# x transposed loaded in two transfers of 512 KB instead of four of 256 KB, in a graph layer and attention kernel

## The chip, the cores and the metric

The kernel runs on one Trainium2 chip, on all eight cores. Each core takes one of the eight batches, with all of the weights and the whole adjacency matrix, and no core waits for another inside the kernel. The metric is the device time of the slowest core in microseconds (us).

## The reference, cut to what matters

Two layers are computed on x, which has the shape (8, 1024, 256), in float32. The first is the one whose start the change touches:

```
q, k, v = x @ Wq.T, x @ Wk.T, x @ Wv.T          # layer 0, per batch
rel = adj.T * (q @ k.T)                         # 1024 x 1024
rel = rel / norm(rel, axis=2)
x = layernorm(x + rel @ v)
q, k, v = x @ Wq1 + bq, x @ Wk1 + bk, x @ Wv1 + bv   # layer 1, 8 heads of 32
attn = softmax(q @ k.T / sqrt(32) + (1 - adj) * -1e9)
x = layernorm(x + (attn @ v) @ Wo + bo)
```

## The kernel before, in words

One program runs per core. It is written out by hand: each engine has its own list of instructions, and semaphores tie the lists together. TensorE's list is a fixed order of jobs, and nothing is planned at run time.

**Inputs of the first layer.** Besides x, the host hands over x transposed (256 x 1024). It lies in SBUF as `xTin`, 128 partitions by two chunks `c` of 1024 columns. The columns are handled in four pairs of tiles, p = 0 to 3, each of 256 columns. The two layer-0 weights Wq and Wk are multiplied first (`setup`, line 655: 8 matmuls), so that rel needs a single product with x, called A0 here. TensorE then computes G = A0 applied to x transposed, for the first 512 columns in two pieces of 256 columns (`project_g(0)`, line 678: 24 matmuls), the four value jobs `values0(0..3)` (line 695: 12 matmuls each), and then the eight rel tiles (line 642), which multiply G with tiles of x transposed.

**Splitting.** Each float32 operand is used as a high and a low part. ScalarE copies the high part (`high_xT(p)`, line 1000, two instructions for a pair; line 1005 for A0; line 1008 for Wv), VectorE subtracts it for the low part (`low_xT(p)`, line 1161; line 1166 for A0; line 1170 for Wv). Piece 0 of G needs pair 0 of x transposed, piece 1 needs pair 1; `values0(p)` needs pair p and Wv.

**The order on ScalarE at the start** is fixed: `high_xT(0)`, A0's high part, `high_xT(1)`, Wv's high part, `high_xT(2)`, `high_xT(3)`. Each of them holds back those behind it. So A0's high part, and with it the first matmul of G, starts after pair 0 has landed and been copied, however early `setup` has ended.

**The queue of loads.** All of these loads are issued by SyncE, in its program order, on one DMA queue. The order is Wq, Wk, x transposed pairs 0 and 1; a wait for Wq and Wk; Wv and pair 2; a wait for pair 0; pair 3; a wait for pair 1; the three layer-1 weights (line 450); then the adjacency matrix in halves of columns, four transfers of 1 MB (line 456), with biases and x between. A pair is 256 rows of 1 KB: 128 partitions by two chunks.

**Before the first product** TensorE multiplies an identity with itself (line 648, `WARM` = 7), and twice more between `setup` and G (`rewarm`, line 662).

Of the kernel before, what the change touches and what calls it, by code (L numbers as in the profile page):

```python
# [32 lines left out]
P = 128  # L33
C = D // P
T = N // P
HALF = 512
# [30 lines left out]
PAIRS = T // 2  # L67
# [44 lines left out]
def done(name):  # L112

    return INDEX[name] + 1
# [70 lines left out]
def build(nc, x, xt, adj, wq0, wk0, wv0, wq1, bq1, wk1, bk1, wv1, bv1, wo1, bo1, out):  # L185
    with ExitStack() as ctx:
# [3 lines left out]
        def sem(name):  # L190
            return ctx.enter_context(nc.semaphore(name))
# [3 lines left out]
        def overlay(size, *sets):  # L195

            found = []
            for one in sets:
                with ExitStack() as place:
                    for name, shape, dt in one:  # L200
                        found.append(place.enter_context(nc.sbuf_tensor(name, shape, dt)))
            sb(sets[0][0][0] + "_place", [P, size])
            return found
# [22 lines left out]
        x1, xTin = overlay(T * D, [("x1", [P, T, D], F32)], [("xTin", [P, C, N], F32)])  # L226
# [17 lines left out]


        pt, nr, rel, xT, v0l, k1, G, _, x1Tb = overlay(
            2 * HPG * T * GQ + (NRING - 1) * N,
            [("pt", [P, 2, HPG, T, GQ], F32), ("nr", [P, NRING - 1, N], F32)],
# [57 lines left out]

        mask_ready = sem("mask_ready")
        x_in = sem("x_in")
        xT_in = [sem(f"xT_in{p}") for p in range(PAIRS)]

        xT_high = sem("xT_high")
        xT_low = sem("xT_low")
# [68 lines left out]
        xTv = xt.rearrange("(c p) n -> p c n", p=P)  # L381
# [13 lines left out]
        def load_k(sp, hg, cols, inc, rows=None):  # L395

            for j in range(HPG):
                for r in rows or range(HPG if hg else PARTS):
                    sp.dma_start((KS1 if hg else KS0)[r * HD:(r + 1) * HD, j, cols],
                                 (k1 if hg else k0)[j * HD:(j + 1) * HD, r % 2, cols]).then_inc(ks_in[hg][j], inc)  # L400

        def load_q(sp, g):

            _, hg, q0, _, _ = unit(g * UPG)
            for j in range(HPG):
                for r, src in enumerate((qhi, qhi, qlo)):
                    sp.dma_start(QS[r * HD:(r + 1) * HD, g % 2, j, :],
                                 src[j * HD:(j + 1) * HD, hg, q0:q0 + GQ]).then_inc(qs_in[g % 2][j], 16)
# [5 lines left out]
        def raw_home(name):  # L414

            _, h, w = name
            hg, q = divmod(w, 2)
            cols = slice(h * HALF, (h + 1) * HALF)
            t = T // 2 + 2 * (RAW.index(name) % 2)
            raw = xs[:, t:t + 2].rearrange("p t d -> p (t d)")  # L420
            return (raw, qhi[:, hg, cols], qlo[:, hg, cols]) if q else (raw, k1[:, 0, cols], k1[:, 1, cols])

        def load_first_q(sp):

            for j in range(HPG):
                for r, src in enumerate((qhi, qhi, qlo)):
                    sp.dma_start(QS[r * HD:(r + 1) * HD, :, j, :],
                                 src[j * HD:(j + 1) * HD, 0, 0:2 * GQ].rearrange("p (g q) -> p g q", g=2)) \
                      .then_inc(qs_in[0][j], 16)

        @block.sync
        def _(sp):

            def load_xT(p):

                cols = slice(2 * p * P, 2 * (p + 1) * P)
                sp.dma_start(xTin[:, :, cols], xTv[:, :, cols]).then_inc(xT_in[p], 16)

            for w, src in enumerate((wq0, wk0)):
                sp.dma_start(w0[:, w], src.rearrange("(p c) e -> p c e", c=C)).then_inc(w0_in, 16)  # L440
            load_xT(0)
            load_xT(1)
            sp.wait_ge(w0_in, 16 * 2)
            sp.dma_start(w0[:, 2], wview(wv0)).then_inc(wv0_in, 16)
            load_xT(2)
            sp.wait_ge(xT_in[0], 16)
            load_xT(3)
            sp.wait_ge(xT_in[1], 16)
            for w, src in enumerate((wq1, wk1, wv1)):
                sp.dma_start(w1in[:, w], wview(src)).then_inc(w1_in, 16)  # L450

            for h in range(2):
                cols = slice(h * HALF, (h + 1) * HALF)
                for k in range(ADJ):
                    tiles = slice(k * T // ADJ, (k + 1) * T // ADJ)
                    sp.dma_start(negmask[:, tiles, cols], adjv[:, tiles, cols]).then_inc(adj_in[h][k], 16)
                if h == 0:
                    for dst, src in ((bqc, bq1), (bkc, bk1)):
                        for c in range(C):
                            sp.dma_start(dst[:, c:c + 1], src[c * P:(c + 1) * P].rearrange("(p a) -> p a", a=1)) \  # L460
                              .then_inc(b1_in, 16)
                    sp.dma_start(xs[:], xv).then_inc(x_in, 16)
            sp.dma_start(wo[:], wview(wo1)).then_inc(wo_in, 16)
            for dst, src in ((bvb, bv1), (bob, bo1)):
                sp.dma_start(dst[:], row(src).to_broadcast([P, D])).then_inc(wo_in, 16)
            first, second = slice(0, HALF), slice(HALF, N)

            sp.wait_ge(drained, 1 + done(("qk", 0, 0)))
            sp.wait_ge(stacks_ready, 2)
            load_k(sp, 0, first, 16)  # L470
            sp.wait_ge(drained, 1 + done(("qk", 0, 1)))
            load_first_q(sp)

            sp.wait_ge(drained, 1 + done(("qk", 1, 0)))
            load_k(sp, 0, second, 16, (0, 1))

            sp.wait_ge(drained, 1 + done(("qk", 0, 2)))
            sp.wait_ge(cut_p, 1)
            load_k(sp, 1, slice(0, N), 32)

            for g in range(2, GROUPS):


                sp.wait_ge(scores, 1 + (g - 1) * UPG)
                if g == GROUPS // HG:
                    sp.wait_ge(cut_p, len(RAW))
                load_q(sp, g)


            for n, (first, end) in enumerate(OUT_TILES):  # L490
                sp.wait_ge(*((y_pool, POOL_TILES[first]) if first in POOL_TILES else (y_ready, OUR_TILES[n])))
                sp.dma_start(ov[:, first:end], x1[:, first:end]).then_inc(out_done, 16)
            sp.wait_ge(out_done, 16 * len(OUT_TILES))
# [488 lines left out]
        def _(act):  # L982
# [12 lines left out]
            def high_xT(p):  # L995

                cols = slice(2 * p * P, 2 * (p + 1) * P)
                act.wait_ge(xT_in[p], 16)
                for c in range(C):
                    act.activation(xT[:, 0, c, cols], xTin[:, c, cols], ACT.Copy).then_inc(xT_high, 1)  # L1000


            high_xT(0)
            act.wait_ge(setup_pe, 1)
            act.activation(A0[:, 0], PS[:, SUMS:SUMS + C, 0:D], ACT.Copy).then_inc(setup_high, 1)
            high_xT(1)
            act.wait_ge(wv0_in, 16)
            act.activation(wv0T[:, 0], w0[:, 2], ACT.Copy).then_inc(wv0_high, 1)
            high_xT(2)
            high_xT(3)  # L1010
            def high_v0(h):
# [423 lines left out]
```

## Time and profile before

| | us |
|---|---|
| median of 3 runs | 228.94 |
| lowest and highest run | 228.87, 245.91 |
| the profiled execution, its own time | 230.29 |
| span of its slowest core (core 5) | 228.2 |
| spans of the eight cores | 225.2 to 228.2 |
| TensorE busy on core 5 | 219.8 (96%) |
| VectorE, ScalarE, GpSimd busy | 174.8, 156.8, 77.5 |

The time of an execution is what the metric counts; the span runs from the first to the last instruction of a core in the trace, and the profiled execution was 2.1 us longer than its longest span. In the rows, PE is TensorE's matmuls, PEld its weight loads, DVE is VectorE, ACT is ScalarE, POOL is GpSimd, SPq is SyncE's queue of instructions. L678 is line 678 of the kernel before. In the trace the transferred weights are written to `pt`, in whose place they lie at the start.

### The profile page before, as it was taken

The page shows a single profiled execution, that of the slowest core. Times are in us where ns is not written, and L with a number is a line of the kernel's source. Part 1 is how long each engine was busy: PE and PEld are TensorE (multiplying, and loading weights), DVE is VectorE, ACT ScalarE, POOL GpSimd, SP SyncE. Part 2 cuts the span into 40 slices and gives each one's busy share as a digit, 9 for nine tenths or more (in the row PEclk, how much of TensorE's full clock was granted, in tenths as well). Part 3 has the DMA queues.
Part 4 walks back from the last instruction along what each step waited for, and adds up shares of the span by engine and source line. Part 5 has one row for each costly group of instructions (what it writes and reads, how often), then busy time and mean ns, then how long its engine had stood idle before and what let it go on. Part 6 is the DMA issues. An engine that isn't in the chain of part 4 may idle for free.

```text
span 228.2 us, 4802 instructions; the slowest of 8 cores (225.2 to 228.2 us)
## 1 busy us (share of the span) xinstructions
PE 219.8 (96%) x1804; PEld 174.1 (76%) x1804; DVE 174.8 (77%) x320; ACT 156.8 (69%) x279; POOL 77.5 (34%) x97
## 2 busy tenths in 40 slices
PE   6999999999999999999999999999999999999991
PEld 5798889988999888786677676767677677666780
DVE  0287992588716768999798898898897997986864
ACT  2454895058830419999979889889889888876600
POOL 8100582178512905036032121220310320570352
PEclk9999999999999999999999999999999999999999
DMA  5898990000044241961110110100101100010012
GB/s 131 216 255 273 279 297 27 0 1 0 3 108 102 70 115 40 212 153 50 46 37 0 37 36 8 52 12 19 54 3 28 44 0 3 0 46 3 3 46 93
DMA packets 14214, 16.56 MB, mean 73 GB/s; under 512 B 2928, under 2 KB 10608, under 8 KB 14192
## 3 DMA queue, kind: packets, MB, share of 16 engines
q1 hardware_dynamic: 14000, 16.00, 25.9%
q10 hardware_dynamic: 192, 0.26, 0.4%
q8 instruction: 14, 0.23, 0.4%
q14 instruction: 8, 0.07, 0.1%
HBM read 8.39 MB, written 1.05 MB: 41 GB/s over the span
## 4 chain that ended last, share of the span: by engine, by line
PE 87%; ACT 5%; DMA 3%; DVE 2%; issue 1%; SPq 0%; POOLq 0%; POOL 0%; DVEq 0%
PE PS L855 25%; PE PS L642 23%; PE PS L871 12%; PE PS L820 12%; PE PS L759 3%; PE PS L678 3%; PE PS L695 2%; ACT nr L1091 2%; DMA pt<-in_L_gnn_Wk 2%; PE PS L891 2%; PE PS L655 2%; ACT pt L1123 1%; PE PS L905 1%; DMA KS<-k 1%; PE PS L742 1%; PE PS L720 1%
## 5 line engine op out<-in xcount | busy, mean ns | idle before, releaser
L1297 DVE CUSTOM_DVE_ANT_0 nr<-PS,negmask 128x1024 f32<-128x1024 f32 x48 | 57.6, 1220 | 8.1 <-PE PS L820 7.3
L1091 ACT ACTIVATE nr<-nr,least 128x1024 f32<-128x1024 f32 x48 | 55.1, 1148 | 4.9 <-DVE least L1297 4.8
L855 PEld LDWEIGHTS PS<-ident,nr 128*128 128x128 f32 x384 | 41.5, 141 | 14.9 <-issue 11.3
L855 PE MATMUL PS<-ident,nr 128*128 128x128 f32 x384 | 50.7, 279 | 0.9 <-ACT nr L1091 0.5
L1123 ACT ACTIVATE pt<-PS 128x512 f32<-128x512 f32 x64 | 38.1, 596 | 15.5 <-PE PS L855 15.2
L1384 DVE COPY pt<-PS 128x512 f32<-128x512 f32 x56 | 38.5, 691 | 4.9 <-PE PS L855 4.8
L820 PE MATMUL PS<-KS,QS 128*128 128x512 f32 x128 | 39.3, 419 | 0.2
L575 POOL TENSOR_TENSOR rrow<-rowsum,minus 128x8 f32<-128x8 f32 (+1 forms) x8 | 12.5, 1562 | 59.9 <-ACT xs L1091 59.9
L871 PE MATMUL PS<-pt,vs 128*32 128x256 f32 x448 | 30.2, 385 | 0.0
L820 PEld LDWEIGHTS PS<-KS,QS 128*128 128x128 f32 x128 | 21.2, 189 | 3.5 <-DVE least L1297 0.9
L642 PE MATMUL PS<-v0h,rel 128*128 128x256 f32 x128 | 23.8, 284 | 0.0
L871 PEld LDWEIGHTS PS<-pt,vs 128*32 128x32 f32 x448 | 11.6, 109 | 15.0 <-issue 10.0
L642 PE MATMUL PS<-G,xT 128*128 128x512 f32 x96 | 22.5, 391 | 0.0
L1030 ACT ACTIVATE rel<-PS 128x512 fp32r<-128x512 f32 x16 | 9.7, 604 | 16.3 <-DVE PS L1203 15.8
L642 PEld LDWEIGHTS PS<-G,xT 128*128 128x128 f32 x96 | 17.8, 188 | 3.6
L642 PEld LDWEIGHTS PS<-v0h,rel 128*128 128x128 f32 x128 | 20.2, 191 | 0.1
L1297 DVE CUSTOM_DVE_ANT_0 xs<-PS,negmask 128x1024 f32<-128x1024 f32 x16 | 19.5, 1218 | 0.0
L1091 ACT ACTIVATE xs<-xs,least 128x1024 f32<-128x1024 f32 x16 | 18.4, 1151 | 0.4 <-DVE least L1297 0.4
L642 PE MATMUL PS<-v0l,rel 128*128 128x256 f32 x64 | 18.1, 283 | 0.0
L855 PE MATMUL PS<-ident,xs 128*128 128x128 f32 x128 | 17.4, 278 | 0.0
L526 POOL TENSOR_TENSOR QO<-QO,sq 128x512 f32<-128x512 f32 x12 | 15.6, 1296 | 3.1 <-ACT sq L1034 1.7
L855 PEld LDWEIGHTS PS<-ident,xs 128*128 128x128 f32 x128 | 14.0, 141 | 1.8 <-issue 0.6
(121 smaller groups left out, 308.1 us busy)
## 6 DMA issues: line engine op xcount, KB each, us to landing
negmask<-in_adj SPq DMA_DIRECT2D x4, 1024.0 KB, 14.2
KS<-k SPq DMA_DIRECT2D x16, 128.0 KB
QS<-QO SPq DMA_DIRECT2D x48, 32.0 KB, 1.9
KS<-k SPq DMA_DIRECT2D x20, 64.0 KB, 2.0
xTin<-in_xT SPq DMA_DIRECT2D x4, 256.0 KB, 5.2
xs<-in_x SPq DMA_DIRECT2D x1, 1024.0 KB, 13.1
QS<-qlo SPq DMA_DIRECT2D x24, 32.0 KB, 1.9
out<-x SPq DMA_DIRECT2D x3, 256.0 KB, 2.2
```

Of the source, the lines that this page charges most:

```text
L526: pool.tensor_tensor(sums, sq[:, (i - 1) % SQ] if m == 1 else sums, sq[:, i % SQ], ALU.add) \
L575: pool.tensor_tensor(rrow[:, cols], rowsum[:, units], minus[:, cols], ALU.pow).then_inc(rrow_ready, 1)
L642: last = mm(to, stationary(r), moving(k), start=first and n == 0, stop=final and n == 2)
L678: last = mm(to[m][:, p * width:(p + 1) * width], A0[:, r, c, m * P:(m + 1) * P], xT[:, k, c, cols], start=(k == c == r == 0), stop=(k == 1 ...
L820: last = mm(PS[:, 2 * (u % 2) + h], QS[:, g % 2, j, qi * P:(qi + 1) * P].bitcast(F32R), (KS1 if hg else KS0)[:, j, h * HALF:(h + 1) * HALF ...
L855: last = nc.tensor.transpose(PS[:, to, i * P:(i + 1) * P], ring[u % NRING][:, t * P:(t + 1) * P], ident[:])
L871: last = mm(PS[j * HD:(j + 1) * HD, SUMS, 0:GQ], vs[:, t, h * HD:(h + 1) * HD], pt[:, g % 2, j, t, :], start=(t == 0), stop=(t == T - 1))
L1030: act.activation(rel[:, 0, m, :], PS[:, bank(("rel", h, m))], ACT.Copy).then_inc(high, 1)
L1091: act.activation(ring[u % NRING], ring[u % NRING], ACT.Exp, bias=least[:, u:u + 1], scale=-1.0, accum_out=rowsum[:, u:u + 1]).then_inc(pro ...
L1123: act.activation(pt[:, g % 2, j, 0:TH, qi * P:(qi + 1) * P], PS[:, piece_bank(("a", u))].rearrange("p (t q) -> p t q", q=P), ACT.Copy) \
L1297: v.tensor_tensor_reduce(out=ring[u % NRING], in0=PS[:, k:k + 2].rearrange("p k n -> p (k n)"), in1=negmask[:, q0 // P + qi], scale=1.0, s ...
L1384: v.tensor_copy(pt[:, g % 2, j, TH:T, qi * P:(qi + 1) * P], PS[:, piece_bank(("b", u))].rearrange("p (t q) -> p t q", q=P)).then_inc(pt_b, 1)
```

## The change

x transposed comes in two transfers, each of a half of the columns (512 columns, 512 KB, 256 rows of 2 KB). The first is issued where pairs 0 and 1 were; the second stands behind Wv, where pair 2 was, and pair 3's place and one wait are gone. The layer-1 weights wait for the first half, where they waited for pair 1. ScalarE's copies keep their size and order; pairs 0 and 1 now wait for the first half, pairs 2 and 3 for the second.

```
-        xT_in = [sem(f"xT_in{p}") for p in range(PAIRS)]
+        xT_in = [sem(f"xT_in{h}") for h in range(2)]
...
-            def load_xT(p):
-                cols = slice(2 * p * P, 2 * (p + 1) * P)
-                sp.dma_start(xTin[:, :, cols], xTv[:, :, cols]).then_inc(xT_in[p], 16)
+            def load_xT(h):
+                cols = slice(h * HALF, (h + 1) * HALF)
+                sp.dma_start(xTin[:, :, cols], xTv[:, :, cols]).then_inc(xT_in[h], 16)
...
             load_xT(0)
-            load_xT(1)
             sp.wait_ge(w0_in, 16 * 2)
             sp.dma_start(w0[:, 2], wview(wv0)).then_inc(wv0_in, 16)
-            load_xT(2)
+            load_xT(1)
             sp.wait_ge(xT_in[0], 16)
-            load_xT(3)
-            sp.wait_ge(xT_in[1], 16)
             for w, src in enumerate((wq1, wk1, wv1)):
...
             def high_xT(p):
                 cols = slice(2 * p * P, 2 * (p + 1) * P)
-                act.wait_ge(xT_in[p], 16)
+                act.wait_ge(xT_in[2 * p // PAIRS], 16)
```

## Rows read from the trace of the kernel before

**Rows 1.** The page of core 5: its head, and the chain's shares by engine

```profile
span 228.2 us, 4802 instructions; the slowest of 8 cores (225.2 to 228.2 us)
...
PE 87%; ACT 5%; DMA 3%; DVE 2%; issue 1%; SPq 0%; POOLq 0%; POOL 0%; DVEq 0%
```

**Rows 2.** Span and clock by core: microseconds, mean granted TensorE clock

```profile
core 0: 226.5 us, clock 0.996
...
core 3: 227.0 us, clock 0.995
core 4: 225.2 us, clock 0.995
core 5: 228.2 us, clock 1.000
core 6: 227.1 us, clock 1.000
```

**Rows 3.** Chain up to 16 us, cores 0, 3, 4, 5, 6: start, us, what

```profile
8.47 3.45 PE PS L678 x24
...
8.92 3.47 PE PS L678 x24
...
7.23 3.46 PE PS L678 x24
...
9.99 3.46 PE PS L678 x24
...
9.14 3.45 PE PS L678 x24
```

**Rows 4.** Core 6, timeline 4 to 20 us: start, us, engine, line, operation [idle before]

```profile
5.46 2.70 SPq L437 DMA_DIRECT2D xTin<-in_xT  x2
...
7.79 0.72 ACT L1000 ACTIVATE xT<-xTin 128x256 fp32r<-128x256 f32 x2 [5.65 <-DMA xTin<-in_xT]
...
9.14 3.45 PE L678 MATMUL PS<-xT,A 128*128 128x256 f32 x24 [1.50 <-ACT A L1005]
...
12.43 5.76 PE L695 MATMUL PS<-wv0T,xT 128*128 128x256 f32 x48
...
13.36 0.73 ACT L1000 ACTIVATE xT<-xTin 128x256 fp32r<-128x256 f32 x2 [2.46 <-DMA xTin<-in_xT]
```

**Rows 5.** SyncE's first layer-1 weight issue, timelines of cores 0, 3, 4, 5, 6

```profile
7.98 0.37 SPq L450 DMA_DIRECT2D pt<-in_L_gnn_Wq  x1
...
8.51 0.37 SPq L450 DMA_DIRECT2D pt<-in_L_gnn_Wq  x1
...
6.38 0.37 SPq L450 DMA_DIRECT2D pt<-in_L_gnn_Wq  x1
...
7.81 0.37 SPq L450 DMA_DIRECT2D pt<-in_L_gnn_Wq  x1
...
8.71 0.37 SPq L450 DMA_DIRECT2D pt<-in_L_gnn_Wq  x1
```

**Rows 6.** Timelines of cores 3 (first), 4 and 5 (last three): copies, setup matmuls

```profile
7.57 0.72 ACT L1000 ACTIVATE xT<-xTin 128x256 fp32r<-128x256 f32 x2 [5.43 <-DMA xTin<-in_xT]
...
4.56 1.89 PE L655 MATMUL PS<-pt 128*128 128x256 f32 x8
...
5.42 3.78 PE L655 MATMUL PS<-pt 128*128 128x256 f32 x8 [0.55 <-DMA pt<-in_L_gnn_Wk]
6.74 0.72 ACT L1000 ACTIVATE xT<-xTin 128x256 fp32r<-128x256 f32 x2 [4.60 <-DMA xTin<-in_xT]
...
9.24 0.60 ACT L1005 ACTIVATE A<-PS 128x512 fp32r<-128x512 f32 x1 [1.78 <-PE PS L655]
```

**Rows 7.** Core 5, two stretches: 1 KB rows, then 2 KB rows; last figure GB/s

```profile
9.00:12.00 3.00, 2.98 (x19) 2.54 (x18) 2.13 (x6) 2.57 (x7) 0.00 (x0) 1.00 0.93 253
...
16.00:19.00 3.00, 3.00 (x28) 3.00 (x27) 1.52 (x4) 1.56 (x3) 0.00 (x0) 1.00 1.00 329
```

**Rows 8.** Core 5, timeline 12 to 40 us: first rel tiles masked, G's second half

```profile
22.45 1.30 DVE L1203 TENSOR_TENSOR PS<-PS,negmask 128x512 f32<-128x512 f32 x2 [0.65 <-DMA negmask<-in_adj]
...
27.96 0.68 DVE L1153 TENSOR_TENSOR rel<-PS,rel 128x512 fp32r<-128x512 f32 x1
...
29.83 2.96 PE L678 MATMUL PS<-xT,A 128*128 128x512 f32 x12
```

## The prediction

> **What bounds the kernel now.** I read the page of the slowest core first. TensorE is busy for 96% of the span and makes up 87% of the chain of waits [rows 1]. So a change of loads can matter in two ways only: through the moment at which TensorE's unbroken work begins, or by starving it later. The next view is the list of cores, beside the chain of each core over its first 16 us. The first matmul of G (line 678) starts at 8.47, 8.92, 7.23, 9.99 and 9.14 us on cores 0, 3, 4, 5 and 6 [rows 3], and their spans are 226.5, 227.0, 225.2, 228.2 and 227.1 us [rows 2]. Span less start is 218.0, 218.1, 218.0, 218.2 and 218.0. That is the main reading: a late start of G is paid in full at the end, an early one is kept in full, and nothing after it differs between the cores. The spread of 3 us between the cores is the spread of their starts. The time is therefore the latest start of G among the cores, plus 218.1, plus the 2.1 us by which the profiled execution's 230.29 exceeds its span of 228.2.
>
> What sets the start differs by core. On core 6 it is the load. ScalarE sat idle for 5.65 us until pair 0 of x transposed landed at 7.79; two copies and A0's high part then took until the first matmul at 9.14, which is 1.35 us, and TensorE stood idle for 1.50 us [rows 4]. Core 3 is the same kind, with pair 0 at 7.57 [rows 6] and G at 8.92, again 1.35 us. On core 5 it is TensorE's own `setup`: pair 0 landed at 6.74, but the 8 matmuls of line 655 took 3.78 us, and A0's high part waited for them until 9.24 [rows 6]. Core 4 did the same 8 matmuls in 1.89 us, exactly half. So core 5 ran them at the lower of the clock's two levels, 1.2 GHz, and core 4 at 2.4 GHz; core 5 had idled for 0.55 us before them. The granted clock of the rows stands at 1.00 on both cores there, so the durations decide here.
>
> The profiled execution is 1.35 us above the median of 228.94. Without core 5 its slowest core would be core 6 with 227.1 + 2.1 = 229.2, near the median. I take core 5's slow `setup` for something that the median runs have not had in full, and count from core 6. By the median, its slowest core starts G at 228.94 - 2.1 - 218.1 = 8.7 us.
>
> **The first half of x transposed.** Pairs 0 and 1 become one transfer with one completion, so ScalarE's very first copy now waits for the data of pair 1 too, and A0's high part stands behind that copy. When did pair 1 land? SyncE waited for it before the first layer-1 weight, so that issue marks it: 7.98, 8.51, 6.38, 7.81 and 8.71 us on cores 0, 3, 4, 5 and 6 [rows 5]. The bytes ahead in the queue are the same as before (Wq, Wk, 512 KB). If the half lands when pair 1 did, G starts 1.35 us later: at 9.33, 9.86, 7.73 and 10.06 on cores 0, 3, 4 and 6. Core 5 stays at 9.99, since 7.81 + 0.72 of copies is 8.53, ahead of the end of `setup`. Cores 3 and 6 lose 0.94 and 0.92 us.
>
> **Longer rows.** The trace has no 2 KB rows of x transposed. The nearest are the adjacency's, which moved at 329 GB/s on core 5 from 16 to 19 us, against 253 GB/s for rows of 1 KB from 9 to 12 us [rows 7]. For 512 KB this is 1.59 us against 2.07, so at most 0.48 us earlier; at the other end, the stretches differ in what the other cores ask of memory at the time, and the gain is nothing, or a loss of the same 0.48. I take 0.15, nearer to nothing, because a quiet stretch explains much of the 329. The Trainium skill, DMA: Bandwidth & Descriptors, section Specifications, puts the least transfer for line rate at 512 B, which speaks against this part of the change: 1 KB rows would be long enough already. By that the gain would be 0 and the forecast 0.15 higher; the two stretches differ by 76 GB/s, which neither confirms nor refutes it.
>
> **Issues and waits on SyncE.** Two of four issues of x transposed go, out of a queue that spends 0.37 us on an issue of weights [rows 5]; they lay beside the transfers, so 0. The wait for pair 1 and the wait for pair 0 become one wait for the half, which comes at pair 1's time. So the three layer-1 weights, the adjacency, the biases and x, all queued behind it, are issued at their old times within the ±0.48 above. Wv keeps its place; it is needed first at 12.43 on core 6 [rows 4], and more time for it is given, not less: 0.
>
> **The second half.** It is issued right behind Wv, at 5.46 on core 6, with pair 3's part no longer held until 7.79 [rows 4]. ScalarE copies pairs 2 and 3 when it lands. On core 6 pair 3's copies ran at 13.36, the latest shown. `values0(2)` begins half way through the value jobs, 12.43 + 2.88 = 15.3 [rows 4], and `values0(3)` at 16.8, all later still if G starts later. Landing by 13.36 leaves 1.9 us less the copies; cost 0. If that cover were gone TensorE would wait between values jobs, microsecond for microsecond. That the last 256 KB are asked for 2.3 us sooner can crowd other cores whose first half is still on its way: 0 to 0.7 us (0.7 is what lies between core 6's landing and core 0's [rows 5], as a measure of how far traffic shifts one), and I take 0.05.
>
> **Later work.** The first adjacency quarter lands on core 5 with VectorE waiting 0.65 us at 22.45, while TensorE goes on; G's second half starts at 29.83, and the fourth rel tile, which frees the last of its banks, is drained at 27.96 + 0.68 = 28.64 [rows 8]. That leaves 1.2 us, and a later G widens it. Cost 0.
>
> **Sum.** 0.92 - 0.15 + 0.05 = 0.8 us. Against the profiled execution: core 6 gives 227.1 + 0.8 + 2.1 = 230.0, and core 5 would hide it at 230.3, unchanged. Against the median: 228.94 + 0.8 = 229.7.
>
> **The rivals.** *Not slower.* The half lands near the time of pair 0, or the slowest core is one whose `setup` runs late, like core 5, in most executions. For it: core 5 is the slowest core of the only trace, and the half's gain from longer rows could be 0.48. Against it: 1.35 us lie between the trace and the median, which core 5's case would not leave. With 0.92 - 0.48 and half of the rest covered, the time is 228.9 to 229.3. Chance 0.30.
>
> *Crowding.* The second halves of the quick cores come whole and early (core 4 has its weights, and issues, by 4.56 [rows 6], 4 us ahead of core 6's landing) and delay the slow cores' first half by up to 0.7: 229.7 + 0.7 = 230.4. Chance 0.09.
>
> *The clock.* TensorE now stands idle between `setup` and G for 1.50 + 0.92 = 2.4 us on core 6. Idle of 1.50 us was followed by matmuls at full pace [rows 4], but 0.55 us on core 5, before the clock had risen, went with 8 matmuls at half pace [rows 6]. If G's two pieces ran at 1.2 GHz, they would take about 2.96 us more, by the row of the same columns at full level in 12 matmuls of 512 columns [rows 8]: 229.7 + 3.0 = 232.7, slower by 1.6%. It passes 2%, which is 233.5, if the value jobs' first 0.8 us are caught too, and with all of their 5.76 us it is 238.4. It decides once one core of eight is caught. Chance 0.05 for G alone and 0.02 beyond. The Trainium skill, TensorE: Matmul & The Clock Gate, Part 1, says that an idle array falls back to the lower level; by that rule the same idle stretch would give the 232.7 here. The trace agrees that a low level exists and costs double; it does not show a fall after 1.5 us.
>
> *Better than 2%* would need 4.6 us off a start that is at 8.7: no core has it below 7.2. Chance 0.01.
>
> **How the numbers follow.** The forecast, the first half at pair 1's time, has 0.53: 229.7, its own range 229.2 to 230.2. Not slower 0.30, crowding 0.09, clock 0.07, better 0.01. The range goes down to 228.8 for the second case, up to 230.6 for the third, and leaves out the clock, the gain and a little of each end. About 2% is what a measurement of this kernel can tell from no change; within it lie forecast, the first two rivals and the lesser clock case, 0.97; slower 0.02, faster 0.01.
>
> **What would show it.** In the changed kernel's trace, ScalarE's first copy should start at 7.5 to 8.8 us on the late cores, the first layer-1 weight issue within 0.1 us of it, and G 1.35 us later; TensorE's idle time before G, charged to A0's high part, should be there on nearly all cores. Span less start of G should stay at 218.1. The 48 value matmuls should still take 5.8 us. Wrong would be a first copy at 6.7 on the late cores (the transfer is quicker than I think), a start of G with 24 matmuls well above 3.5 us (the clock), or span less start off by more than 0.3 (something late in the second half or the adjacency).

## The result

The changed kernel is slower by half a per cent. Its 16 runs have a median of 230.9 us against 230.11 us for 16 of the kernel before; the ratio is 1.0048, with a 95% interval of 1.0025 to 1.0070. Both medians include executions that the ratios and all counts below leave out, four of the kernel before at 245.7 to 246.2 us, which are of a slow state of the chip, and two of the changed kernel at 233.4 and 234.93 us; the counted runs alone have medians of 229.04 and 230.42 and means of 229.46 and 230.47. Run again beside the experiments, the changed kernel gave 1.0086 (1.0057 to 1.0114). Taken at their middles, the two ratios are losses of 1.1 and 2.0 us; their intervals overlap from 1.0057 to 1.0070.

The kernel before was not where three runs had put it. Its times come in two groups, 228.86 to 229.10 (7 runs) and 230.08 to 230.40 (5 runs). Of the first three runs two lay in the lower group and none in the upper; the third took 245.91.

The profiled execution of the changed kernel took 232.52 us. Its cores, with span and granted clock:

```profile
core 0: 226.8 us, clock 0.998
core 1: 227.4 us, clock 1.000
...
core 3: 226.8 us, clock 0.995
core 4: 230.7 us, clock 0.990
core 5: 226.2 us, clock 0.996
core 6: 226.8 us, clock 0.994
```

Seven cores lie at 226.0 to 227.4 us, inside the 225.2 to 228.2 of [rows 1]. One core, 4, makes the time. The chain of core 4 up to 30 us (start, us, what) shows why; it answers to [rows 3]:

```profile
1.64 8.56 DMA xTin<-in_xT
...
10.22 0.72 ACT xT L997 x2
10.94 0.49 ACT A L1002
...
11.57 4.47 PE PS L675 x24
16.04 5.65 PE PS L692 x48
```

The first half of x transposed, issued at 1.64, was on its way for 8.56 us. G (now line 675) started at 11.57, and its 24 matmuls took 4.47 us, against 3.45 to 3.47 in [rows 3]. So two things went wrong on this core: a landing at 10.2 us, and a slow G behind it. The second stands in a table of stretches of core 4, to be read in its last three columns (granted clock, DMA share, GB/s); the two figures after the stretch's length are TensorE's busy time and instructions:

```profile
6.00:7.00 1.00, 0.90 (x7) 0.65 (x5) 0.00 (x0) 0.00 (x0) 0.67 (x1) 1.00 0.87 173
7.00:8.00 1.00, 0.00 (x0) 0.00 (x0) 0.00 (x0) 0.00 (x0) 0.00 (x0) 1.00 0.96 227
8.00:9.00 1.00, 0.00 (x0) 0.00 (x0) 0.00 (x0) 0.00 (x0) 0.00 (x0) 1.00 0.95 367
9.00:10.00 1.00, 0.00 (x0) 0.00 (x0) 0.00 (x0) 0.00 (x0) 0.00 (x0) 1.00 0.24 92
10.00:11.00 1.00, 0.00 (x0) 0.00 (x0) 0.00 (x0) 0.78 (x3) 0.00 (x0) 1.00 0.07 25
11.00:12.00 1.00, 0.43 (x2) 0.47 (x3) 0.55 (x1) 1.00 (x4) 0.00 (x0) 0.63 0.45 89
12.00:13.00 1.00, 1.00 (x7) 1.00 (x7) 1.00 (x4) 1.00 (x4) 0.00 (x0) 0.50 0.83 252
13.00:14.00 1.00, 1.00 (x6) 1.00 (x6) 1.00 (x3) 0.78 (x3) 0.00 (x0) 0.50 0.99 341
```

TensorE had nothing to do for 4.67 us after its setup. The granted clock then fell to 0.50 (1.2 GHz) just as G began. Span less start of G is 230.7 - 11.57 = 219.1 here, 1.0 us more than the 218.1 of the kernel before. The bytes kept coming meanwhile, at 227 and 367 GB/s from 7 to 9 us, with Wv and the second half queued behind. From 1 to 10 us this core moved some 1.79 MB (0.86 of it in the four rows from 6 us on), nearly all of the 1.84 MB that it had asked for by then (Wq, Wk, Wv and both halves). So the core was not short of bandwidth as a whole; it waited for the last parts of the first half, while almost everything queued behind them had come. The Trainium skill, DMA: Bandwidth & Descriptors, section Why a DMA increments its semaphore by 16 and not by 1, says that a transfer is spread over up to 16 engines that finish independently, and that only the full count means that all of it has landed. One lagging engine would look like this, and a DMA share of 0.07 from 10 to 11 us is about one engine's of 16; that is an argument from a share, and the rows do not name an engine.

An ordinary core with a late landing, core 1 (its chain up to 16 us), keeps the arithmetic of the prediction: 7.95 + 1.35 = 9.30, and 227.4 - 9.30 = 218.1.

```profile
7.95 0.72 ACT xT L997 x2
...
9.30 3.45 PE PS L675 x24
```

### The profile page after: what moved, and what is told of

The parts are those of the page before. It is cut to its first block, busy times and chain, and to the rows that moved or that the text cites. A ratio compares the mean times of both kernels' runs of the same rounds, so it can differ in the third digit from the quotient of the medians.

```text
span 230.7 us, 4800 instructions; the slowest of 8 cores (226.0 to 230.7 us)
## 1 busy us (share of the span) xinstructions
PE 218.3 (95%) x1804; PEld 173.7 (75%) x1804; DVE 174.3 (76%) x320; ACT 156.5 (68%) x279; POOL 77.5 (34%) x97
## 4 chain that ended last, share of the span: by engine, by line
PE 87%; ACT 5%; DMA 4%; DVE 2%; issue 1%; SPq 0%; POOLq 0%; POOL 0%; DVEq 0%
PE PS L852 25%; PE PS L639 24%; PE PS L868 12%; PE PS L817 12%; DMA xTin<-in_xT 4%; PE PS L756 4%; PE PS L675 3%; PE PS L692 2%; ACT nr L1088 2%; PE PS L888 2%; ACT pt L1120 1%; PE PS L902 1%; PE PS L739 1%; PE PS L717 1%; DVE x L1240 1%
```

## The experiments

All ratios are to the kernel before, run in between on the same chip, and carry 95% intervals. Theory A: G may start only when the whole first half has landed, the slowest of eight cores sets the time, and the change makes every core wait for the later landing.

**The changed kernel again** (no edit).

> The changed kernel once more, beside the three variants, so that all stand against the same runs of the kernel before. Theory A (G may start only when the whole first half has landed, and the slowest of eight cores sets the time): ratio 1.004 to 1.008, its slowest core's G start 9.0 us or later with ScalarE's first copy right behind a landing, in most runs. Theory B (the first ratio was a chance mix of executions): within 0.2% of the kernel before.

Measured: 1.0086 (1.0057 to 1.0114). Theory B, a chance mix, falls. In the profiled execution the slowest core, 6, made its first copy at 8.88 and started G at 10.22, with span less start 219.4: a late landing and a fallen clock again, behind an idle of only 1.87 us.

```profile
10.22 3.99 PE L675 MATMUL PS<-xT,A 128*128 128x256 f32 x18 [1.87 <-ACT A L1002]
```

**Only the first half in one transfer.**

```
-            load_xT(0)
-            load_xT(1)
+            sp.dma_start(xTin[:, :, 0:HALF], xTv[:, :, 0:HALF]).then_inc(xT_in[0], 16)
...
             load_xT(3)
-            sp.wait_ge(xT_in[1], 16)
```

> Only the first half comes in one transfer of 512 KB; the second half comes in two pairs of 256 KB, the last of them held until the first half has landed. Theory A: the same loss as the full change, ratio 1.004 to 1.008. Rival, crowding (the second half asked for whole and early delays other cores' first half): most of the loss goes, ratio 1.000 to 1.003.

Measured: 1.0064 (1.0040 to 1.0089). The loss of the full change is there. (The edit to ScalarE's waits that goes with it is left out above: pairs 0 and 1 wait for `xT_in[0]`.) One core of its profile, 5, also shows another late landing that the prediction had costed at nothing: Wv was 7.98 us on its way, and after G the value jobs waited for it (chain up to 60 us). Its span was 228.7 for a start of G at 8.80.

```profile
4.68 7.98 DMA pt<-in_L_gnn_Wv
...
12.69 0.64 ACT wv0T L1006
...
14.09 5.63 PE PS L693 x46
```

**Only the second half in one transfer.**

```
             load_xT(0)
             load_xT(1)
...
-            load_xT(2)
-            sp.wait_ge(xT_in[0], 16)
-            load_xT(3)
+            sp.dma_start(xTin[:, :, HALF:N], xTv[:, :, HALF:N]).then_inc(xT_in[2], 16)
             sp.wait_ge(xT_in[1], 16)
...
-                act.wait_ge(xT_in[p], 16)
+                act.wait_ge(xT_in[min(p, 2)], 16)
```

> Pairs 0 and 1 stay two transfers; only the second half comes in one transfer behind Wv. Theory A: no loss, ratio 0.998 to 1.002, because nothing before the value jobs waits for it. Rival, crowding: the loss of the full change, ratio 1.004 to 1.008, with pair 0 landing later than 7.8 us on the slowest cores.

Measured: 0.9998 (0.9974 to 1.0022). No loss, and the rival of crowding falls: a whole second half asked for early does not delay the other cores by enough to be seen.

**Only the wait.** ScalarE's first copy waits for pairs 0 and 1; all transfers as before.

```
             def high_xT(p):
                 act.wait_ge(xT_in[p], 16)
+                if p == 0:
+                    act.wait_ge(xT_in[1], 16)
```

> The four transfers of the kernel before, in their order and with rows of 1 KB; the one edit is that ScalarE's first copy waits for pair 1 too. Theory A: the same loss as the full change or somewhat more, since the longer rows are missing, ratio 1.004 to 1.010. Rival, the large transfer itself is what comes late now and then (as on the core whose half landed at 10.2 us): ratio 1.000 to 1.003 and no landing above 9 us in the profile.

Measured: 1.0108 (1.0074 to 1.0141), above both measurements of the changed kernel, though its interval overlaps that of the second. The timeline of core 3 says what was added unasked:

```profile
8.15 1.28 ACT L1002 ACT_TABLE_LOAD   x1 [8.15 <-DMA xTin<-in_xT]
9.44 0.72 ACT L1002 ACTIVATE xT<-xTin 128x256 fp32r<-128x256 f32 x2
...
10.79 3.45 PE L678 MATMUL PS<-xT,A 128*128 128x256 f32 x17 [3.40 <-ACT A L1007]
```

With two waits ahead of the first copy, the load of ScalarE's function table ran only behind the landing of pair 1, at 8.15 us, where SyncE's first layer-1 weight issue stands at 8.09; in the changed kernel it ran in the idle start, at 0.87 us on core 4. G follows the landing by 1.28 + 1.35 us. The run measures the wait and 1.28 us more on such cores, so it was made again with a copy of one column ahead of all waits:

```
+            act.wait_ge(consts, 6)
+            act.activation(early[:], ones[:], ACT.Copy)
+            act.wait_ge(xT_in[1], 16)
             high_xT(0)
```

> The wait for pair 1 alone again. In the first form of it the trace showed ScalarE's table load of 1.28 us between the landing and the first copy, so its 1.011 is the wait and that load together. Here a copy of one column ahead of all waits draws the table load to the start; the four transfers are as before. Theory A (the wait for the later landing is the cost, and the longer rows give a little of it back): ratio 1.004 to 1.009, first copy within 0.1 us of pair 1's landing. Rival (the table load was most of the 1.011, and the single transfer is what costs in the changed kernel): ratio below 1.003.

Measured: 1.0043 (1.0017 to 1.0069). On core 4 SyncE and ScalarE now leave the same landing together, and G follows 1.35 us behind:

```profile
8.41 0.37 SPq L451 DMA_DIRECT2D pt<-in_L_gnn_Wq  x1
8.42 0.72 ACT L1001 ACTIVATE xT<-xTin 128x256 fp32r<-128x256 f32 x2 [6.07 <-DMA xTin<-in_xT]
...
9.77 3.48 PE L679 MATMUL PS<-xT,A 128*128 128x256 f32 x24 [2.36 <-ACT A L1009]
```

So the wait alone, with rows of 1 KB and four transfers, costs as much as the first measurement of the change. Whether the single large transfer adds something of its own stays open: 1.0043 lies below 1.0064 and 1.0086, but the intervals overlap.

**The changed kernel with more products to keep the clock up.**

```
-REWARM = 2
+REWARM = 6
```

> The changed kernel with six instead of two identity products between setup and G (12 records of about 0.12 us instead of 4, some 1 us more). Theory C (part of the loss is the clock, which falls on the cores that idle longest: 1.0 us of the profiled execution's slowest core): the granted clock stays at 1.00 behind G's start on cores that idle up to 3 us, span less G's start comes back to 218.1, ratio to the kernel before lower by 0.002 to 0.004 than the changed kernel's 1.0048 and 1.0086. Rival (only landings count): unchanged, 1.005 to 1.009; or up to 0.7 us worse where setup sets the start, since the products stand ahead of G.

Measured: 1.0052 (1.0025 to 1.0079). This does not decide it. In the profiled execution no core fell: core 7 started G at 9.72 after 1.74 us of idle, in 3.46 us. But over its eleven runs 11 spans lie above 228.5, and four of them still have a granted clock below 0.993 (in the changed kernel's runs it is 16 of 19). On cores set by setup G came later: on core 5 setup ended at 7.93 and G began at 9.03, 1.1 us behind instead of 0.8.

**Pair 0's high part copied by VectorE**, in the kernel before and in the changed one, so that A0's high part no longer stands behind it on ScalarE.

```
-            high_xT(0)
             act.wait_ge(setup_pe, 1)
...
+            act.wait_ge(xT_high, C)
             high_xT(1)
...
+            dve.wait_ge(xT_in[0], 16)
+            for c in range(C):
+                v.tensor_copy(xT[:, 0, c, 0:2 * P], xTin[:, c, 0:2 * P]).then_inc(xT_high, 1)
             dve.wait_ge(setup_high, 1)
```

> The kernel before with pair 0's high part copied by VectorE, which is idle then, so that A0's high part does not stand behind it on ScalarE. On cores set by the landing G should start some 0.8 us after it instead of 1.35; on cores set by setup nothing changes. If landings set the slowest core half of the time: ratio 0.997 to 1.000. Rival (setup sets it almost always): 0.999 to 1.001.

> The changed kernel with the same edit. Theory A says that the landing of the first half sets its slowest core nearly always, so the whole 0.5 us or so comes back: ratio to the kernel before 1.002 to 1.006, about 0.0025 under the changed kernel's own 1.0048 and 1.0086. Rival (the slowest core is set elsewhere): no difference from those two.

Measured: 1.0003 (0.9985 to 1.0021) on the kernel before, 1.0018 (0.9997 to 1.0039) on the changed one. The same edit gives nothing on the kernel before, and the changed kernel with it stands at 1.0018, a little lower than expected. That is clear of the 1.0086, but its interval overlaps that of the 1.0048. On core 6 of the changed kernel with the edit, the copy follows a late landing at 9.27 and G starts 0.55 us later, not 1.35 (timeline):

```profile
9.27 0.49 DVE L1164 CAST xT<-xTin 128x256 fp32r<-128x256 f32 x2 [9.27 <-DMA xTin<-in_xT]
...
9.82 3.42 PE L675 MATMUL PS<-xT,A 128*128 128x256 f32 x24 [2.52 <-DVE xT L1164]
```

So the edit does not lift the wait for the half; it takes 0.8 us off what stands behind it.

The profile of the kernel before with the edit also has the case of core 5 in [rows 6] twice, on cores 1 and 7 with spans of 228.2 and 228.1. On core 1 the layer-0 weights land late, TensorE idles, and setup runs at half pace:

```profile
5.61 3.78 PE L655 MATMUL PS<-pt 128*128 128x256 f32 x8 [0.73 <-DMA pt<-in_L_gnn_Wk]
```

**A longer start, and Wk on another queue.** These four ran on another chip than the eight before them, and the changed kernel itself was not run beside them. They look for the upper group of the kernel before, and for a version that beats both.

```
-WARM = 7
+WARM = 9
```

> The kernel before with nine instead of seven identity products at the start (18 records instead of 14, 0.24 us each at 1.2 GHz, so they end near 5.6 instead of 4.67 us). It covers the wait for late layer-0 weights, behind which the clock of core 5 in the trace of before rose late and setup took 3.78 us. Theory D (that wait makes the slow group of the runs of before, 229.9 to 230.4 against 228.9 to 229.4): the slow group goes, no setup of 3.78 us that starts after 5 us, all runs at about 229.0 to 229.6, ratio 0.997 to 1.000. Rival (the clock rises as late as before and setup only starts later): ratio 1.001 to 1.004.

Measured: 0.9990 (0.9960 to 1.0019). Nine of its ten runs lie between 229.09 and 229.99, where the kernel before has 17 of 35 above 230; no `setup` in its profile is longer than 2.84 us. That fits theory D, but the interval holds 1, so the edit is not shown to be faster. One run reached 231.62 by another road: pair 0 landed at 8.53 on core 5, and the clock fell in G (timeline, then stretches).

```profile
9.88 4.52 PE L678 MATMUL PS<-xT,A 128*128 128x256 f32 x23 [2.24 <-ACT A L1005]
...
12.00:13.00 1.00, 1.00 (x7) 1.00 (x6) 1.00 (x3) 0.00 (x0) 0.00 (x0) 0.50 0.59 142
```

Core 4 of the same profile shows in one place what the four transfers are worth. Pair 1 landed at 9.84, later than on any core of [rows 5], and cost nothing: G had started on pair 0 at 9.42, and the span is 227.5. Had ScalarE's first copy waited for pair 1, G would have started at 9.84 + 1.35 = 11.2, an estimate.

```profile
8.07 0.72 ACT L1000 ACTIVATE xT<-xTin 128x256 fp32r<-128x256 f32 x2 [5.93 <-DMA xTin<-in_xT]
...
9.42 3.45 PE L678 MATMUL PS<-xT,A 128*128 128x256 f32 x24 [0.76 <-ACT A L1005]
9.84 0.37 SPq L450 DMA_DIRECT2D pt<-in_L_gnn_Wq  x1
```

It also shows that landings this late come with transfers of 256 KB too.

Next, Wk alone moves to ScalarE's queue, ahead of its first copy:

```
-            for w, src in enumerate((wq0, wk0)):
-                sp.dma_start(w0[:, w], src.rearrange("(p c) e -> p c e", c=C)).then_inc(w0_in, 16)
+            sp.dma_start(w0[:, 0], wq0.rearrange("(p c) e -> p c e", c=C)).then_inc(w0_in, 16)
...
+            act.dma_start(w0[:, 1], wk0.rearrange("(p c) e -> p c e", c=C)).then_inc(w0_in, 16)
             high_xT(0)
```

> The kernel before with Wk issued by ScalarE's queue at about 0.8 us instead of as SyncE's second load, so Wk and pairs 0 and 1 are all asked for some 0.4 us sooner. If landings of weights and pair 0 set the slowest core's start: 0.2 to 0.4 us less, ratio 0.998 to 1.000. Rival (the memory gives no more bytes in that time, or the two queues disturb each other): 1.000 to 1.003.

> The two edits together with eight products: weights land sooner and the identity products end at about 5.15 us, so TensorE hardly idles before setup. Theory D: the slow group of runs goes, ratio 0.996 to 0.999, the version that would beat both kernels. Rival: 1.000 to 1.002.

> The changed kernel with Wk on ScalarE's queue: the first half is asked for 0.4 us sooner. Theory A (its landing sets the slowest core): 0.3 to 0.4 us less than the changed kernel, ratio to the kernel before 1.003 to 1.007, still slower than the same edit on the kernel before by about 0.005. Rival (the landing is set by the whole chip's traffic): 1.005 to 1.009.

Measured: 1.0014 (0.9990 to 1.0038), 1.0001 (0.9966 to 1.0036) and 1.0017 (0.9992 to 1.0041). None is shown to beat the kernel before. Asking some 0.3 us sooner did not land the weights sooner: the mean over eight cores of SyncE's next issue, which waits for them, is 4.87 us in the first of the three and 4.85 before. On its core 1 that issue came only at 6.08 (timeline), and setup ran at half pace from 6.11, where core 5 of [rows 6] began its own at 5.42.

```profile
6.08 0.37 SPq L443 DMA_DIRECT2D pt<-in_L_gnn_Wv  x1
```

The third result speaks against theory A as it was put: it expected the changed order to be slower by about 0.005 than the order before under the same edit, and the two measure the same (1.0017 and 1.0014). None of the 96 spans of the changed order has a granted clock below 0.993. Whether that is the edit or the chip is not shown, and it stays open.

## Why the prediction was wrong

The forecast was 229.7 us, a loss of 0.8 us on 228.94, and a range up to 230.6. The median came out at 230.9, above the range. Two terms failed, the base and the first half's.

**The base.** "I take core 5's slow `setup` for something that the median runs have not had in full, and count from core 6." Setup at half pace behind late weights is no exception. Over all 93 runs of the kernel before beside the experiments, the slowest core's span is below 227.75 in 48 and from 228.0 to under 228.5 in 37, with only three in between and five above. All seven cores of the profiles with a setup of 3.78 us have spans of 228.1 to 228.7, three of them shown here (228.2 in [rows 2], 228.2 and 228.1 above), so the upper group is most likely theirs; the run with `WARM` = 9 did not settle it. The only trace at hand was one of these, and two runs of the lower group outvoted it. A typical run lies higher than 228.94 by 0.5 us in the first series (mean 229.46) and by 0.8 us beside the experiments (mean 229.78). That 230.11 + 0.8 is the measured 230.9 is luck: 230.11 is the median with the four runs at 245.7 to 246.2 us counted in. By the means, the forecast is short by some 0.5 us of base and 0.2 us of loss in the first series, and by 0.8 and 1.2 us in the second.

**The first half's term was too small, and its form wrong.** The sum put the loss at 0.8 us, 0.92 of it for the half, and it measured 1.1 and 2.0. The 0.92 was taken from one execution's two late cores and thought of as a shift of all starts. The runs show less of a shift and a tail. The median span over all cores and runs is 226.8 in the changed kernel's first series and 227.3 in its second, against 226.7 to 226.8 before. But spans above 228.5 are 19 of 184 in the changed kernel and 5 of 744 in the kernel before. With eight cores, 14 of 23 executions have at least one, against 4 of 93. The changed kernel's runs of 233.4 and 234.93 us, which are not in these counts, had cores of 231.4 and 232.9 us, so the tail is longer than counted. A mean over cores is not what the metric takes; the maximum of eight is.

**The clock stood in the sum at nothing, as a rival with 0.07, and it is in most of that tail.** Of the 19 spans above 228.5, 16 have a granted clock below 0.993; of the 5 before, none. A core's mean clock does not say where the low level stood; the two profiles do, and there it costs 1.0 and 1.3 us on top of the landing (219.1 and 219.4 less 218.1), not the 3.0 us that the prediction priced, since the low level lasted some 3.4 us where 3.0 us of loss needs it for nearly 6. Both were named as signs of being wrong: 24 matmuls of G well above 3.5 us (4.47), and span less start off by more than 0.3. The chance was low because [rows 4] showed 1.50 us of idle followed by full pace, and I carried that to 2.4 us. The profiles show idle of 1.87, 2.24 and 4.67 us with a fall and 1.90, 2.36 and 2.76 without, the last on core 7 of the first form of the wait:

```profile
10.66 3.48 PE L678 MATMUL PS<-xT,A 128*128 128x256 f32 x24 [2.76 <-ACT A L1007]
```

In that region it is not the length alone that decides. The Trainium skill, TensorE: Matmul & The Clock Gate, Part 1, says that an idle array falls back to the lower level. The trace agrees now (0.50 from 12 to 14 us on core 4), which it did not before the change.

**What held.** Span less start of G is 218.0 to 218.2 on seven cores of the profile after; the larger exceptions in the other traces are a fallen clock, a late Wv as on core 5 above, and once (core 5 of the kernel before with the copy on VectorE, 219.0) the draining of rel, for which G's second half waited 0.66 us. So the late Wv and the later work, both put at 0, can cost something. The copies and A0's high part are 1.35 us from landing to G. TensorE idled for more than 0.34 us ahead of G on four of the eight cores, not on nearly all; on the other four `setup` set the start. The main mechanism, the wait, is shown by the wait alone, 1.0043, and the copy on VectorE, which shortens the path behind it, agrees. The second half costs nothing: 0.9998; on core 5 of the changed kernel its copies ran at 12.33, ahead of the third value job at 11.35 + 2.88 = 14.2. The longer rows were taken at a gain of 0.15 us; the landings that could show it are the mean over eight cores of pair 1 or of the first half, 7.44, 7.27 and 7.46 us in three traces with pairs (before, second half only, first form of the wait) and 7.28, 7.37 and 7.18 in three with the half (after, again, first half only). That is 0.1 us, inside the scatter of single landings. Crowding did not show.

## What to carry to other kernels

When a program runs alike on several cores and the slowest counts, price an added wait on the latest of all landings, and read every core's start before calling one an exception: two short times do not outweigh a trace that shows a longer one and why. Merging transfers makes their first user wait for the last byte of all; here it brought the data in at most 0.1 us sooner and cost 1.1 to 2.0 us. A wait ahead of the first matmuls can cost twice, when TensorE's clock falls in the idle time before them.

## What the runs showed of the hardware

- A single transfer of 512 KB issued at 1.64 us landed between 5.97 and 10.21 us on the eight cores of one execution, while the slow core moved up to 367 GB/s in all.
- The level of TensorE's clock at the start differs between cores and executions of one program: the same 8 matmuls took 1.89 to 3.78 us, and an idle of 1.87 us was followed by the low level on one core where 2.76 us was not on another.
- A second wait ahead of ScalarE's first function put its table load of 1.28 us behind the later of the two landings (8.15 us, in place of the idle start).
- Moving one of two weight loads to ScalarE's queue did not bring the pair in sooner: 4.87 us in the mean of eight cores, against 4.85 before.
